# Attentions 0 and 2 of a four-layer transformer: halves in twelve slots, one maximum for each bank of 500 scores

## Chip, cores and metric

One Trainium2 chip, one of its cores. The metric is the time of one launch in device microseconds (us); lower is better.

## What is computed

Four layers, each a cross attention and a feed-forward part, on x (32 sequences of 56 rows of 128) and a context of 32 x 1500 x 96, all in float32. The change touches attentions 0 and 2: 16 heads of width 8, and every query row has its softmax over 1500 context rows. Attention 0 is

```python
q = (jnp.einsum('bld,ed->ble', x, Wq) + bq).reshape(b, l, h, dh)
kv = (jnp.einsum('bmc,ec->bme', y, Wkv) + bkv).reshape(b, m, h, 2 * dh)
k, v = (kv[..., :dh], kv[..., dh:])
att = jax.nn.softmax(jnp.einsum('blhd,bmhd->blmh', q, k) * scale, axis=2)
out = jnp.einsum('blmh,bmhd->blhd', att, v).reshape(b, l, d)
return jnp.einsum('bld,ed->ble', out, Wo) + bo
```

and attention 2 is the same without biases and with a mask over the context. Attentions 1 and 3, the feed-forward parts and the norms are outside the change.

## The kernel before, in words

Attentions 0 and 2 run the same function, `attend_turned` (L322), one after the other with other work between. In the trace their tiles are called a0m_ and a2m_. A sequence has 16 x 56 = 896 query rows; they are done in two **halves** of 448 (8 heads). With 32 sequences there are 64 halves, numbered m = 4i + h. Four halves, h = 0 to 3, are a **pair** (two sequences), and `pairs` (L378) runs 13 of the 16 pairs in a hardware loop. Every engine has its own hand-written order of a half (the five functions `half`) and its own waits on semaphores.

A half does the following, and each part works on another stage of the pipeline:

- `turned_scores` (L500): 12 blocks, one for each 125 context rows. TensorE makes the scores of the block with the context on the partitions, 125x448, in two matmuls, into one of three PSUM buffers (`ring`). ScalarE takes the exponential into `prob_t` (`exps`, L812).
- `sums` (L579): the values times the exponentials, three rounds of four blocks, each of three column groups. The third round of a half stands in the next half.
- `scores` (L561): for the half two ahead, the scores the other way round, 112 rows x 1500, in four units of three banks of 500. Only their row maxima are used, to shift the exponentials. TensorE writes a unit in three matmuls into `ps_s`, VectorE reduces the first two banks in one instruction and the third in another (`maxima`, L721). `row_shifts` and `shifts` bring the maxima into the queries' tile `qs`.
- In odd halves `keys` (L529): three matmuls of 500 columns into the ring for the sequence to come. ScalarE copies them to `k_full`, GpSimd splits each into a rounded high part `k_hi` and a low part `k_lo` (`split_keys`, L451), and SyncE spreads the parts by DMA into `ks` (`spread_keys`, L398): six DMAs for one half's heads behind the last `k_lo`, six more one half later (two more for each set with a mask row, in attention 2).
- In even halves `values` (L542): three groups of four matmuls into the ring, copied by ScalarE.
- `denominators` (L594) for the half before, then on VectorE the reciprocal (`invert`), the sum over heads of what GpSimd masked (`own_rows`), and their product (`outputs`). Once in a pair: `queries` (L626, in h = 1), whose low part VectorE makes at L719, and `project` (L638, in h = 0).

The ring is shared: 12 score blocks and 3 keys or values blocks pass through three buffers, in the order that `where` gives, so each block waits for what reads the one three places earlier:

```python
where = {("T", 0): 0, ("T", 1): 1, ("X", 0): 2, ("T", 2): 3, ("X", 1): 4, ("T", 3): 5, ("X", 2): 6}
```

A unit's first score matmul waits for the reduce of the last unit's first two banks, its third matmul for the reduce of the third bank (L571 to L573).

## Time and profile before

| | |
|---|---|
| three runs | 5204.23, 5204.16, 5198.47 us, median 5204.16 |
| profiled execution: its own time | 5194.94 us |
| its span | 5193.2 us |
| TensorE busy over the span | 4377.0 us (84%) |
| VectorE, ScalarE, GpSimd busy | 3365.8, 2280.5, 1442.8 us |
| attention 0, the halves' stage | about 214 to 1170 us |
| attention 2, the halves' stage | about 3666 to 4625 us |

A row of the timeline gives the start, the time from its first start to its last end, the line, the operation with its tiles, and how many stand together (x24). The end of a matmul is modelled and overlaps the next one's start, so costs on TensorE are read from start to start. A float32 matmul shows as two instructions, one in the faster fp32r format as one. In brackets stands how long the engine was idle before and what released it. PEclk is the granted TensorE clock as a share of 2.4 GHz.

### The profile page before, as it was taken

Reading aid. Unit: us, or ns where it says so; the run is one execution under the profiler, and the core shown is the slowest. Engines: PE = TensorE matmul, PEld = TensorE weight load, DVE = VectorE, ACT = ScalarE, POOL = GpSimd, SP = SyncE. Lnnn points to the kernel's source line nnn. Section 1 sums busy time; section 2 is a strip of 40 time slices with the busy share of each in tenths; the row PEclk is TensorE's granted clock in tenths of the full one; section 3 lists DMA queues with packets and bytes.
Section 4 is the critical chain, followed back from the end, with each engine's and each line's share of the span. In section 5 each row is a group of like instructions: output and inputs, shape, how many; then the busy total and the mean of one; then the engine's idle time right before and its main releaser. Section 6 shows DMA issues by size and latency. Waiting matters only on the chain. (4 is left out here: it accounts for less than half of the span.)

```text
span 5193.2 us, 99515 instructions
## 1 busy us (share of the span) xinstructions
PE 4377.0 (84%) x34185; PEld 3713.9 (72%) x34185; DVE 3365.8 (65%) x5857; ACT 2280.5 (44%) x4584; POOL 1442.8 (28%) x1142
## 2 busy tenths in 40 slices
PE   5399999994599999999999577788699999978684
PEld 4277777773499999999999555566477777756573
DVE  4477777766566666666666476677677777764545
ACT  0056656562234333343343254456356665644341
POOL 0234333421211011101110044456333433313320
PEclk7599999996799999999999877788799999988897
DMA  7344444430101101011101200000344444410282
GB/s 239 92 107 96 104 102 98 96 74 10 41 23 28 24 24 33 19 23 33 24 19 24 58 9 1 0 0 1 78 99 104 105 97 104 98 37 25 63 183 48
DMA packets 190679, 316.82 MB, mean 61 GB/s; under 512 B 132372, under 2 KB 140870, under 8 KB 190406
## 3 DMA queue, kind: packets, MB, share of 16 engines
q1 hardware_dynamic: 186822, 294.71, 25.3%
q10 hardware_dynamic: 3584, 18.43, 0.9%
q8 instruction: 175, 2.87, 0.2%
q14 instruction: 98, 0.80, 0.1%
HBM read 146.07 MB, written 19.54 MB: 32 GB/s over the span
## 5 line engine op out<-in xcount | busy, mean ns | idle before, releaser
L1390 ACT ACTIVATE a1m_prob<-a1m_ps_s,a1m_neg_max 128x500 f32<-128x500 f32 x672 | 406.5, 676 | 583.7 <-DVE a1m_neg_max L1326 583.7
L1245 PE MATMUL a1m_ps_o<-a1m_cn,a1m_prob_t 125*128 125x97 f32 x5376 | 638.1, 276 | 0.2 <-issue 0.2
L1245 PEld LDWEIGHTS a1m_ps_o<-a1m_cn,a1m_prob_t 125*128 125x128 f32 x5376 | 624.7, 194 | 0.4 <-issue 0.4
L1323 DVE TENSOR_REDUCE a1m_bank_max<-a1m_ps_s 128x1 f32<-128x500 f32 x672 | 455.4, 678 | 168.2 <-PE a1m_ps_s L1211 166.8
L1211 PE MATMUL a1m_ps_s<-a1m_cxt,a1m_qhi 98*128 98x500 f32 x1344 | 441.2, 409 | 20.8 <-issue 14.0
L1173 POOL TENSOR_TENSOR a1m_cxt<-a1m_raw,g_zeros 98x1500 fp32r<-98x1500 f32 x32 | 86.8, 2713 | 1286.0 <-PE a1m_ps_s L1211 1238.9
L818 ACT ACTIVATE a0m_prob_t<-a0m_ring 125x448 f32<-125x448 f32 x768 | 384.0, 546 | 108.1 <-PE a0m_ring L525 106.6
L818 ACT ACTIVATE a2m_prob_t<-a2m_ring 125x448 f32<-125x448 f32 x768 | 384.2, 546 | 106.8 <-PE a2m_ring L525 105.2
L725 DVE TENSOR_REDUCE a2m_bank_max<-a2m_ps_s 112x1 f32<-112x1000 f32 x256 | 302.5, 1182 | 160.5 <-PE a2m_ps_s L574 160.4
L725 DVE TENSOR_REDUCE a0m_bank_max<-a0m_ps_s 112x1 f32<-112x1000 f32 x256 | 302.5, 1182 | 156.6 <-PE a0m_ps_s L574 156.6
L1227 PE MATMUL a1m_ps_t<-g_ident,a1m_prob 128*125 128x128 f32 x2688 | 379.1, 278 | 0.4 <-ACT a1m_prob_t L1398 0.3
L1227 PEld LDWEIGHTS a1m_ps_t<-g_ident,a1m_prob 128*125 128x125 f32 x2688 | 352.6, 190 | 19.4 <-issue 0.5
L525 PE MATMUL a2m_ring<-a2m_qs,a2m_ks 99*125 99x224 f32 x1536 | 311.6, 312 | 9.2 <-ACT a2m_prob_t L818 8.6
L525 PE MATMUL a0m_ring<-a0m_qs,a0m_ks 99*125 99x224 f32 x1536 | 311.4, 312 | 9.1 <-ACT a0m_prob_t L818 8.3
L574 PE MATMUL a2m_ps_s<-a2m_ks,a2m_qs 97*112 97x500 f32 x768 | 248.5, 431 | 57.6 <-DMA a2m_ks<-ctx_t 41.9
L574 PE MATMUL a0m_ps_s<-a0m_ks,a0m_qs 96*112 96x500 f32 x768 | 247.5, 429 | 52.9 <-DMA a0m_ks<-a0m_k_hi 37.6
L1334 DVE COPY a1m_prob_t<-a1m_ps_t 125x512 f32<-125x512 f32 x448 | 289.2, 686 | 2.2 <-PE a1m_ps_t L1227 0.9
L1398 ACT ACTIVATE a1m_prob_t<-a1m_ps_t 125x512 f32<-125x512 f32 x224 | 134.0, 598 | 353.5 <-PE a1m_ps_t L1227 353.5
L525 PEld LDWEIGHTS a0m_ring<-a0m_qs,a0m_ks 99*125 99x125 f32 x1536 | 228.2, 190 | 81.5 <-issue 45.7
L525 PEld LDWEIGHTS a2m_ring<-a2m_qs,a2m_ks 99*125 99x125 f32 x1536 | 227.9, 190 | 81.5 <-issue 45.7
L1211 PEld LDWEIGHTS a1m_ps_s<-a1m_cxt,a1m_qhi 98*128 98x128 f32 x1344 | 238.6, 191 | 61.6 <-issue 24.7
L1342 DVE RECIPROCAL a1m_den<-a1m_ps_o 128x1 f32<-128x1 f32 x224 | 37.7, 168 | 359.9 <-PE a1m_ps_o L1245 359.9
(787 smaller groups left out, 9827.6 us busy)
## 6 DMA issues: line engine op xcount, KB each, us to landing
a0m_ks<-a0m_k_hi SPq DMA_DIRECT2D x256, 187.5 KB
a2m_ks<-a2m_k_hi SPq DMA_DIRECT2D x256, 187.5 KB
a0m_ks<-a0m_k_lo SPq DMA_DIRECT2D x128, 187.5 KB
a2m_ks<-a2m_k_lo SPq DMA_DIRECT2D x128, 187.5 KB
ctx_t<-cprep_tr ACTq DMA_DIRECT2D x32, 562.5 KB
a0m_raw<-ctx_t SPq DMA_DIRECT2D x32, 562.5 KB
...
```

Of the source, the lines that this page charges most:

```text
L525: r = pe.matmul(out[0:NK, q * hr // 2:(q + 1) * hr // 2], ks[0:kt, b, x, k * NK:(k + 1) * NK], qs[0:kt, b, x * hr // 2:(x + 1) * hr // 2], ...
L574: r = pe.matmul(ps_s[0:ur, k, 0:BK], qs[0:kr, b, at:at + ur], ks[0:kr, b, x, k * BK:(k + 1) * BK], start=True, stop=True)
L725: dve.tensor_reduce(bank_max[:, h % 2, u, 0:1], ps_s[0:ur, 0:2, 0:BK], AX.XY, ALU.max).then_inc(maxed, 1)
L818: act.activation(prob_t[:, (3 * h + k // 4) % 2, k % 4, :], ring[where["T", k] % 3][0:NK, 0:hr], ACT.Exp).then_inc(exped, 1)
L1173: pool.tensor_tensor(cxt[:, h, 0, :], raw[:, h, :], g.zeros[0:CR, 0:1].broadcast_to([CR, S]), ALU.add).then_inc(high_made[h], 1)
L1211: m = pe.matmul(ps_s[:, k, 0:BK], part[:, b, h, at], cxt[:, h, w, keys], start=(part is qhi and w == 0 and h == sequences(u)[0]), stop=(pa ...
L1227: m = pe.transpose(ps_t[(BANKS * u + k) % 2][0:NK, q * P:(q + 1) * P], prob[:, u % 2, t * NK:(t + 1) * NK], g.ident[:])
L1245: m = pe.matmul(ps_o[at, 0:CO], prob_t[:, u % 2, t, at], cn[:, h, t, :], start=(t == 0), stop=(t == KT - 1))
L1323: dve.tensor_reduce(bank_max[:, s, k:k + 1], ps_s[:, k, 0:BK], AX.X, ALU.max).then_inc(bank_maxed, 1)
L1334: dve.tensor_copy(prob_t[:, u % 2, k * GT:(k + 1) * GT, :], ps_t[(BANKS * u + k) % 2][0:NK, :].rearrange("p (t r) -> p t r", t=GT)).then_i ...
L1390: act.activation(prob[:, s, k * BK:(k + 1) * BK], ps_s[:, k, 0:BK], ACT.Exp, bias=neg_max[:, s:s + 1]).then_inc(exped, 1)
L1398: act.activation(prob_t[:, u % 2, 2 * GT:KT, :], ps_t[(BANKS * u + 2) % 2][0:NK, :].rearrange("p (t r) -> p t r", t=GT), ACT.Copy).then_in ...
```

## The change

- A half becomes twelve **slots** on TensorE. Slot k holds turned block k, one bank of the maxima's scores (bank k % 3 of unit k // 3), and in some slots one more piece: keys in slots 0, 2, 4 of odd halves, values in 2, 4, 6 of even ones, the last round of the half before in slots 1 and 3, the shifts in 3, round 0 in 6 and 7, the denominators in 8, round 1 in 9, 10, 11. Queries move to h = 0 (slot 5), the projection to h = 1 (slot 6).
- VectorE takes one maximum for each bank (12 in a half, where there were 8 reduces), and a bank's scores wait for the reduce three slots back.
- The keys' split leaves GpSimd. ScalarE rounds the keys straight from PSUM to `k_hi`, VectorE subtracts from the same PSUM buffer to `k_lo`. `k_full` goes, and the keys' next matmul waits for the last `k_lo`.
- The low part of the queries and the product of sums and reciprocals go from VectorE to GpSimd. The reciprocal is taken one half later, at a half's start, and one more half stands at the end.
- `prob_t` has three buffers instead of two. SyncE's work is as it was. No matmul is added or left out.

```diff
-    where = {("T", 0): 0, ("T", 1): 1, ("X", 0): 2, ("T", 2): 3, ("X", 1): 4, ("T", 3): 5, ("X", 2): 6}
-    for k in range(4, KT):
-        where["T", k] = k + 3
+    turns = ("T0 T1 T2 X0 T3 T4 X1 T5 T6 X2 T7 T8 T9 T10 T11", "T0 X0 T1 T2 X1 T3 T4 X2 T5 T6 T7 T8 T9 T10 T11")
+    where = {(hf, x[0], int(x[1:])): p for hf in range(2) for p, x in enumerate(turns[hf].split())}
...
-        k_full = st.sb("k_full", [P, S])
-        prob_t = st.sb("prob_t", [NK, 2, 4, hr])
-        bank_max, neg_max = st.sb("bank_max", [ur, 2, units, 2]), st.sb("neg_max", [ur, 2, units])
+        prob_t = st.sb("prob_t", [NK, 3, 4, hr])
+        bank_max, neg_max = st.sb("bank_max", [ur, 2, units, BANKS]), st.sb("neg_max", [ur, 2, units])
...
+        def asks(i, h):
+
+            return h == (1 if isinstance(i, int) and i < 0 else 0) and among(i + 1, NP)
...
+            def low_queries(i, h):
+
+                pool.wait_ge(q_rounded, i + 2)
+                if h == 0 and up(4 * i):
+                    pool.wait_ge(own_made, 4 * i)
+                low = slice(2 * qd, 3 * qd)
+                pool.tensor_tensor(qp[low, :], qf[low, :], qp[low, :].bitcast(F32), ALU.subtract).then_inc(q_split, 1)
+
+            def quotient(i, h):
+
+                m, p = 4 * i + h - 2, (h - 2) % 4
+                pool.wait_ge(reduced, m + 1)
+                pool.wait_ge(inverted, m + 1)
+                if p == 0 and up(i):
+                    pool.wait_ge(projected, i)
+                pool.tensor_tensor(av[:, groups * (p % 2):groups * (p % 2 + 1), p // 2, :],
+                                   av_sum[:].rearrange("p (x l) -> p x l", x=groups),
+                                   rec[:].rearrange("p (x l) -> p x l", x=groups), ALU.mult).then_inc(av_made, 1)
...
+                if among(m + 3, halves) and not (isinstance(m, int) and m == -3):
+                    pick_queries(m + 3, i if h == 0 else i + 1, (h + 3) // 2 % 2, (h + 3) % 2, 12 * m)
+                if among(m - 2, halves):
+                    quotient(i, h)
                 if among(m - 1, halves):
                     own_rows(m - 1, (h - 1) % 2)
-                if h % 2 and among(2 * i + h // 2 + 2, total):
-                    for c in range(BANKS):
-                        split_keys(i, h, c)
-                if among(m + 3, halves):
+                if asks(i, h):
+                    low_queries(i, h)
+                if isinstance(m, int) and m == -3:
...
+                if k == (7 if hf else 9):
+                    if x_live and hf:
+                        pe.wait_ge(k_kept, BANKS * (n + 3))
+                    elif x_live:
+                        pe.wait_ge(v_kept, 2 * BANKS * (n + 2))
                 else:
-                    v = free.get(k, 12 * m + k - 2)
+                    first = {0: -2, 1: 0, 2: 1} if hf else {0: -2, 1: -1, 2: 0}
+                    late = (8, 9, 10, 11) if hf else (10, 11)
+                    v = 12 * m + first.get(k, k - 2 if k in late else k - 1)
                     if up(v):
                         pe.wait_ge(exped, v)
-                out = ring[where["T", k] % 3]
+                out = ring[where[hf, "T", k] % 3]
...
+                if c > 0:
+                    pe.wait_ge(k_kept, BANKS * n + c)
+                elif up(m):
+                    pe.wait_ge(exped, 12 * m - 1)
+                elif m == -1:
+                    pe.wait_ge(k_kept, BANKS)
...
+                v = 12 * w + 3 * u + c - 2
+                if up(v):
+                    pe.wait_ge(maxed, v)
+                r = pe.matmul(ps_s[0:ur, c, 0:BK], qs[0:kr, b, at:at + ur], ks[0:kr, b, x, c * BK:(c + 1) * BK],
+                              start=True, stop=True)
+                r.then_inc(scored, 1)
...
+                for k in range(KT):
+                    if live:
                         turned_scores(i, h, k, x_live)
...
                     if maxima:
+                        scores(i, h, k)
+                    if x_live and hf and k in (0, 2, 4):
+                        keys(i, h, k // 2)
+                    for x in ({1: (0, 1), 3: (2,)} if hf else {1: (0, 1, 2)}).get(k, ()) if behind else ():
+                        sums(m - 1, 2 * i + h // 2 - (1 - hf), (h - 1) % 4 // 2, (h - 1) % 2, 2, x)
+                    if x_live and not hf and k in (2, 4, 6):
+                        values(i, h, k // 2 - 1)
+                    if k == 3 and among(m + 1, halves):
+                        shifts(i, h)
+                    if k == 5 and asks(i, h):
+                        queries(i)
+                    for x in {6: (0, 1), 7: (2,)}.get(k, ()) if live else ():
+                        sums(m, n, h // 2, hf, 0, x)
+                    if k == 6 and h == 1 and up(i):
+                        project(i)
+                    if k == 8 and behind:
+                        denominators(i, h)
+                    if k >= 9 and live:
+                        sums(m, n, h // 2, hf, 1, k - 9)
...
+            def low_keys(i, h, c):
+
+                n = 2 * i + h // 2 + 2
+                if c == 0 and up(n):
+                    for x in range(quads):
+                        dve.wait_ge(keys_in[x], 16 * parts * n)
+                dve.wait_ge(high_made, BANKS * n + c + 1)
+                at = slice(c * BK, (c + 1) * BK)
+                dve.tensor_tensor(k_lo[:, at], ring[where[1, "X", c] % 3][:, 0:BK], k_hi[:, at].bitcast(F32), ALU.subtract
+                                  ).then_inc(k_kept, 1)
...
-                dve.wait_ge(scored, 8 * w + 2 * u + 1)
-                dve.tensor_reduce(bank_max[:, h % 2, u, 0:1], ps_s[0:ur, 0:2, 0:BK], AX.XY, ALU.max).then_inc(maxed, 1)
-                dve.wait_ge(scored, 8 * w + 2 * u + 2)
-                dve.tensor_reduce(bank_max[:, h % 2, u, 1:2], ps_s[0:ur, 2, 0:BK], AX.X, ALU.max).then_inc(maxed, 1)
+                for c in range(BANKS):
+                    dve.wait_ge(scored, 12 * w + 3 * u + c + 1)
+                    dve.tensor_reduce(bank_max[:, h % 2, u, c:c + 1], ps_s[0:ur, c, 0:BK], AX.X, ALU.max
+                                      ).then_inc(maxed, 1)
...
+                if among(m - 2, halves):
+                    invert(m - 2)
+                if x_live:
+                    low_keys(i, h, 0)
                 unit(0)
-                if h == 1 and among(i + 1, NP):
+                if x_live:
+                    low_keys(i, h, 1)
+                unit(1)
+                if x_live:
+                    low_keys(i, h, 2)
+                if asks(i, h):
                     queries(i)
                 if live:
-                    invert(m - 1)
-                unit(1)
-                if live:
-                    outputs(i, h)
+                    sum_heads(m - 1)
...
+            def high_keys(i, h, c):
 
...
+                act.activation(k_hi[:, c * BK:(c + 1) * BK], ring[where[1, "X", c] % 3][:, 0:BK], ACT.Copy
+                               ).then_inc(high_made, 1)
...
+                for k in range(7):
+                    exps_of(k)
+                    if k in ((0, 2, 4) if hf else (2, 4, 6)):
+                        extra(k // 2 - (0 if hf else 1))
+                    if k == (3 if hf else 1) and among(m - 1, halves):
+                        keep_sums(m - 1, (h - 1) % 2)
+                    if k == 3 and among(m + 1, halves):
+                        keep_shifts(i, h)
+                if h == 1 and up(i):
                     out(i)
-                exps_of(11)
+                exps_of(7, 8, 9, 10, 11)
```

The order on TensorE at the start of half h = 3 in the loop. L574 and L583 are one bank's scores for maxima (x3: a unit), L525 and L537 a turned block, L539 and L552 keys, L608 denominators, L598 sums; ISA and REGISTER_ALU rows set up the value of a wait. Before:

```order
L574 MATMUL a0m_ps_s<-a0m_ks,a0m_qs 112x500 x3
L539 MATMUL a0m_ring<-a0m_raw,a_wk 128x500
L522 REGISTER_ALU
L525 MATMUL a0m_ring<-a0m_qs,a0m_ks 125x224 x2
L538 REGISTER_ALU
L539 MATMUL a0m_ring<-a0m_raw,a_wk 128x500
L518 ISA
L525 MATMUL a0m_ring<-a0m_qs,a0m_ks 125x224 x2
L608 MATMUL a0m_ps_m<-a0m_o_sb,a0m_sel 128x168 x3
```

and after:

```order
L583 MATMUL a0m_ps_s<-a0m_ks,a0m_qs 112x500
L552 MATMUL a0m_ring<-a0m_raw,a_wk 128x500
L537 MATMUL a0m_ring<-a0m_qs,a0m_ks 125x224 x2
L582 REGISTER_ALU
L583 MATMUL a0m_ps_s<-a0m_ks,a0m_qs 112x500
L590 REGISTER_ALU
L598 MATMUL a0m_ps_o<-a0m_prob_t,a0m_vals 32x168 x8
L537 MATMUL a0m_ring<-a0m_qs,a0m_ks 125x224 x2
L583 MATMUL a0m_ps_s<-a0m_ks,a0m_qs 112x500
L547 REGISTER_ALU
L552 MATMUL a0m_ring<-a0m_raw,a_wk 128x500
```

The three banks that stood together are one bank in each slot, with a turned block before each. Between two keys' matmuls stand two blocks, two banks and two groups of sums, where one block stood.

The order on VectorE at the start of half h = 1 in the loop. L725, L727 and L723 are the reduces, L709, L716 and L719 the queries, L748 and L745 the reciprocal. Before:

```order
L725 TENSOR_REDUCE a0m_bank_max<-a0m_ps_s 112x1
L726 REGISTER_ALU
L727 TENSOR_REDUCE a0m_bank_max<-a0m_ps_s 112x1
L708 REGISTER_ALU
L709 TENSOR_TENSOR a0m_qf<-a0m_ps_m,a_bq 96x448
L715 ISA
L716 CAST a0m_qp<-a0m_qf 96x448
L719 TENSOR_TENSOR a0m_qp<-a0m_qf,a0m_qp 32x448
L748 RECIPROCAL a0m_rec<-a0m_ps_m 128x168
```

and after:

```order
L745 RECIPROCAL a0m_rec<-a0m_ps_m 128x168
L712 ISA
L713 ISA
L715 TENSOR_TENSOR a0m_k_lo<-a0m_ring,a0m_k_hi 128x500
L722 ISA
L723 TENSOR_REDUCE a0m_bank_max<-a0m_ps_s 112x1
L722 REGISTER_ALU
L723 TENSOR_REDUCE a0m_bank_max<-a0m_ps_s 112x1
L722 REGISTER_ALU
L723 TENSOR_REDUCE a0m_bank_max<-a0m_ps_s 112x1
L713 REGISTER_ALU
L715 TENSOR_TENSOR a0m_k_lo<-a0m_ring,a0m_k_hi 128x500
```

The reciprocal stands first now, the low keys between every three reduces, and the queries have left this half.

## Rows read from the trace of the kernel before

**Rows 1.** Busy time in a stretch of attention 0: length, PE, PEld, DVE, ACT, POOL, PEclk, DMA share, GB/s

```profile
400.00:500.00 100.00, 94.64 (x996) 75.97 (x994) 74.79 (x106) 62.43 (x136) 36.10 (x34) 1.00 0.52 115
```

**Rows 2.** Timeline of PE: the shifts' transposes, one group in each half, first and last used

```profile
300.98 0.55 PE L622 MATMUL a0m_ps_m<-g_ident,a0m_shift 112*32 112x112 f32 x4
...
1115.88 0.55 PE L622 MATMUL a0m_ps_m<-g_ident,a0m_shift 112*32 112x112 f32 x4
...
3755.78 0.55 PE L622 MATMUL a2m_ps_m<-g_ident,a2m_shift 112*32 112x112 f32 x4
...
4573.02 0.55 PE L622 MATMUL a2m_ps_m<-g_ident,a2m_shift 112*32 112x112 f32 x4
```

**Rows 3.** Timeline of PE at full clock: values, turned blocks, denominators, scores, sums, shifts

```profile
691.05 1.04 PE L557 MATMUL a0m_ring<-a_wv,a0m_raw 97*125 97x128 f32 x8
691.84 0.46 PE L525 MATMUL a0m_ring<-a0m_qs,a0m_ks 99*125 99x224 f32 x2
692.14 1.02 PE L608 MATMUL a0m_ps_m<-a0m_o_sb,a0m_sel 128*128 128x168 f32 x6
692.89 0.96 PE L574 MATMUL a0m_ps_s<-a0m_ks,a0m_qs 96*112 96x500 f32 x3
693.68 1.04 PE L557 MATMUL a0m_ring<-a_wv,a0m_raw 97*125 97x128 f32 x8
...
695.08 0.97 PE L589 MATMUL a0m_ps_o<-a0m_prob_t,a0m_vals 125*32 125x168 f32 x24
695.98 0.48 PE L525 MATMUL a0m_ring<-a0m_qs,a0m_ks 99*125 99x224 f32 x2
...
696.98 0.38 PE L525 MATMUL a0m_ring<-a0m_qs,a0m_ks 99*125 99x224 f32 x2
...
697.51 0.68 PE L525 MATMUL a0m_ring<-a0m_qs,a0m_ks 99*125 99x224 f32 x4
```

**Rows 4.** The same: the projection between two turned blocks; keys, queries, keys, denominators

```profile
612.79 0.38 PE L525 MATMUL a0m_ring<-a0m_qs,a0m_ks 99*125 99x224 f32 x2
...
614.27 0.89 PE L525 MATMUL a0m_ring<-a0m_qs,a0m_ks 99*125 99x224 f32 x6
...
3851.91 1.00 PE L539 MATMUL a2m_ring<-a2m_raw,a_wk 97*128 97x500 f32 x2
...
3853.73 1.02 PE L539 MATMUL a2m_ring<-a2m_raw,a_wk 97*128 97x500 f32 x2
...
3854.80 1.02 PE L608 MATMUL a2m_ps_m<-a2m_o_sb,a2m_sel 128*128 128x168 f32 x6
```

**Rows 5.** Waits of PE from 400 to 900 us: total, times, longest

```profile
PE a0m_ps_s L574 <- DMA a0m_ks<-a0m_k_hi: 12.5, 9, 1.5
```

**Rows 6.** From the last low keys to the next half's scores: POOL, PE, and the clock

```profile
652.57 1.27 POOL L462 TENSOR_TENSOR a0m_k_lo<-a0m_k_full,a0m_k_hi 128x500 fp32r<-128x500 f32 x1
...
658.53 1.13 PE L574 MATMUL a0m_ps_s<-a0m_ks,a0m_qs 96*112 96x500 f32 x3 [1.36 <-DMA a0m_ks<-a0m_k_hi]
...
660.00:662.00 2.00, 2.00 (x11) 2.00 (x10) 1.07 (x2) 0.52 (x2) 0.00 (x0) 0.50 0.97 237
```

**Rows 7.** Timeline of DVE: a reduce of 500 and the two operations behind it

```profile
637.38 0.66 DVE L727 TENSOR_REDUCE a0m_bank_max<-a0m_ps_s 112x1 f32<-112x500 f32 x1
637.96 0.73 DVE L754 TENSOR_REDUCE a0m_av_sum<-a0m_own_o 128x168 f32<-128x504 f32 x1
```

**Rows 8.** Groups of instructions: busy us, mean ns (L761: min/median/max of one)

```profile
L748 DVE RECIPROCAL a0m_rec<-a0m_ps_m 128x168 f32<-128x168 f32 x64 | 77.3, 1207 | 95.7 <-PE a0m_ps_m L608 95.2
L1884 DVE TENSOR_TENSOR f2mm_up<-f2mm_sg,f2mm_ps_u 128x448 f32<-128x448 f32 x64 | 39.8, 622 | 76.2 <-PE f2mm_ps_w L1823 76.2
L719 DVE TENSOR_TENSOR a0m_qp<-a0m_qf,a0m_qp 32x448 fp32r<-32x448 f32 x16 | 24.9, 1557 | 0.5
L761 DVE TENSOR_TENSOR a0m_av<-a0m_av_sum,a0m_rec x64: 332/334/1083, 287.5 to 1169.3; 128x168 f32<-128x168 f32 x64
```

**Rows 9.** Timeline of PE: the first scores of half h = 0 of the first pair

```profile
260.12 1.56 PE L574 MATMUL a0m_ps_s<-a0m_ks,a0m_qs 96*112 96x500 f32 x3 [5.33 <-DMA a0m_ks<-a0m_k_hi]
```

More of the change, by code:

```diff
@@ new lines, in scores, with sums @@
+                v = 12 * w + 3 * u + c - 2
[4 more added lines that the diff above has]
+                r.then_inc(scored, 1)
+            def sums(m, n, b, hf, r, x):
+                if x == 0:
+                    pe.wait_ge(exped, 12 * m + 4 * r + 4)
+                    if r == 0:
+                        pe.wait_ge(v_kept, 2 * BANKS * (n + 1))
+                        if up(m):
+                            pe.wait_ge(o_kept, m)
+                cols = slice(x * gw, min((x + 1) * gw, hr))
+                for q in range(4):
+                    at = slice(q * qd, (q + 1) * qd)
+                    y = pe.matmul(ps_o[at, cols], vals[:, b, 4 * r + q, groups * hf + x, :], prob_t[:, r, q, cols],
+                                  start=(r == 0 and x == 0), stop=(r == 2 and x == groups - 1),
+                                  tile_position=(0, q * qd))
+                if x == groups - 1:
+                    y.then_inc(summed, 1)
```

198 lines of the change are left out of this document (45 added, 153 removed).

## The prediction

> **What bounds the kernel now.** Read first the busy times by stretch: inside attention 0 TensorE is busy 94.6 of 100 us at full clock, VectorE 74.8, ScalarE 62.4 [rows 1]. So TensorE sets the pace, and the question is how long it needs for a pair of sequences (four halves) when it never waits. Second, the timeline of TensorE gives the pair as it is. The shifts stand once in each half. From 300.98 to 1115.88 us lie 57 halves, 14.25 pairs: 57.19 us a pair in attention 0. In attention 2, from 3755.78 to 4573.02, also 57 halves: 57.35 us [rows 2].
>
> Third, the price of each piece from start to start at full clock. A values group takes 0.79 us, a turned block 0.30, the denominators 0.75, a unit's three banks 0.79, a round of sums 0.90, the shifts 0.53 less a turned block, 0.23 [rows 3]. Keys and a turned block are 1.07 (3853.73 to 3854.80), so keys 0.77; keys, block and queries are 1.82, so queries 0.75; projection and block 1.48, so the projection 1.18 [rows 4]. A pair holds 48 blocks (14.4), 16 units (12.6), 12 rounds (10.8), 6 values groups (4.7), 6 keys (4.6), 4 denominators (3.0), 4 shifts (0.9), one of queries and projection (1.9). Sum: **53.0 us of pure TensorE work**. The change keeps all of it. What it can win is the 4.2 us above that in each pair.
>
> Of those, about 1.4 is a wait for the keys' DMA, once a pair: nine times in 500 us, 12.5 us [rows 5]. The last low keys end on GpSimd at 653.84, TensorE starts the scores that need them at 658.53, 4.7 us later, having been idle for 1.36. After it the clock is granted at 0.50, the lower level of 1.2 GHz, for some 4 us [rows 6]; that doubles the cost in the pairs where it happens, not in all. The rest, some 2 us, is many waits of 0.2 to 0.5 us for maxima and exponentials.
>
> **The new half, slot by slot.** Time 0 is the start of an odd half on TensorE. Prices as above: block plus bank 0.56, keys 0.77, a third of a round 0.30.
>
> VectorE comes from the last half. Its last bank is ready at about -0.1; its reduce (0.66 [rows 7]) and the three small operations of the shifts, some 0.2 each, end at 1.1, the reciprocal (1.21, which the next overlaps a little) at 2.25 [rows 8]. Then the first low keys. No row shows this operation. The nearest is L1884, also one PSUM and one SBUF operand: 622 ns for 448 columns, so about 0.68 for 500 and 0.62 to the next start [rows 8]. The far end is L719, 1.56 us with both operands in SBUF [rows 8]; below the nearest row it can't go, with more columns. I take 0.62. A reduce of 500 costs 0.58 to the next start, though it lasts 0.66 [rows 7].
>
> So the first low keys are done at 2.9, three reduces at 4.6, the second low keys at 5.2. TensorE reaches the second keys' matmul at 0.56 + 0.77 + 0.56 + 0.60 + 0.56 = 3.05, after 2.9. The third it reaches at 3.05 + 0.77 + 0.56 + 0.30 + 0.23 + 0.56 = 5.5, after 5.2. Neither waits. The reduces of slots 3 to 5 end at 7.5 (the bank of slot 5 is written at 6.9), the third low keys at 8.1. Block 7 needs these. In h = 3 TensorE is there at 7.9 and waits 0.3; in h = 1 the projection stands before, so it isn't late. From slot 8 on VectorE (sum over heads at 8.85, then a reduce each 0.58) is ahead of the bank three slots on. Half h = 3 takes 13.0 for 12.7 of work, h = 1 takes 13.9. In even halves VectorE has no low keys (12 x 0.58, reciprocal 1.13, sum over heads 0.75, the small operations 0.6 and, in h = 0, some 1.1 for the queries: 10.5 of 13.6) and I find nobody late. ScalarE keeps its work, 62% of a 14.2 us half or 9 us [rows 1]. GpSimd loses the split, of which one low part alone takes 1.27 us [rows 6], and gains two small operations at places where it idled; if they cost 1 us each, the product still ends by 4 us of its half, and the projection in slot 6 needs it at 8.
>
> The walk gives 53.3 us a pair. It leaves out small lags, so 53.3 is one bound. The other is that the 2 us of small waits stay: 55.0. I take 53.85, nearer the walk, since one place was late in it, by 0.3.
>
> **The DMA wait.** Last low keys at 8.1, plus the 4.7 that the row shows, is 12.8; the next half starts at 13.0 and its first bank after a block, at 13.3. The wait goes, with 0.5 to spare, and with it the fall of the clock. This is the tightest step. SyncE's queue isn't changed, and the six DMAs for the other heads need only be there a half later.
>
> **Edges.** Before the loop the first half h = 0 waits 5.33 us for keys [rows 9], behind a split that GpSimd does in series. The new order has those low keys some 5 to 6 us earlier. I take 6 us from each attention (bounds 2 and 9), and add 1 us each for the half that is added at the end, whose reciprocal comes later.
>
> **The sum.** Attention 0: (57.19 - 53.85) x 14.25 = 47.6. Attention 2: (57.35 - 53.85) x 14.25 = 49.9. Edges 12 less 2. Together -107.5 us. The profiled execution took 5194.9, so 5087.4. The median of the three runs is 9.2 above that execution; I carry half of this: **5092 us**, 2.2% under the median.
>
> **A rule against the split of the reduces.** The row shows that the operation behind a 500 reduce starts after 0.58 us, before its 0.66 is over [rows 7]. The Trainium skill (VectorE: DVE Perf Modes, the section on the TRN2 errata) gives 120 cycles plus the columns for one instruction from PSUM, and says that many small tiles pay the fixed part each time. By it a reduce of 500 is an estimated 646 ns, and the three of a unit cost 0.13 us more than the two did. The 0.66 agrees; whether the fixed part can overlap when each reduce has its own wait is the rival "full price" below.
>
> **Rivals.**
>
> *Full price (0.10).* Each reduce holds VectorE for its 0.66, 0.08 more. Six stand before the third low keys: these come 0.5 later, block 7 of h = 3 waits 0.8, and the keys land 0.5 later, just in time. 0.55 us more a pair, 28.5 pairs: 5108.
>
> *The DMA wait stays (0.15).* If the low keys end 0.8 later than in my walk, or the DMAs take longer with the mask rows of attention 2, there is a wait of up to 1.4 again, and the clock's fall behind it at 1.6 in half of the pairs: 53.85 + 1.4 + 0.8 = 56.05. Against now 16 + 19 + 10: 5155. For it: 0.5 us to spare is little. Against: it takes several lags together.
>
> *The waits change places (0.08).* TensorE now asks for a maximum in each slot and for VectorE before two keys' matmuls and block 7. If each pair still loses 4 us in small waits, only the edges are won, or nothing: 5185 to 5205, say 5195.
>
> *VectorE becomes the bound in odd halves (0.09), slower.* If the low keys cost what L719 did, 1.56, and the reduces 0.68: first low keys at 3.8, second keys' matmul 0.8 late, second low keys at 7.4 and the third keys' matmul 2 late, third low keys at 11.2, block 7 two to three late. VectorE then has 12 x 0.68 + 3 x 1.56 + 0.75 + 0.6 + 1.13 = 15.3 of its own in an odd half, and with the chain it comes to 16.0. A pair is 32.0 + 26.5 = 58.5, 1.2 more than now, 28.5 times, less some gain at the edges: 5225. It decides from about 1.4 us for each low keys. For it: L719 is the only subtraction of a high part in this stage. Against: L761, also with two SBUF operands, takes 0.33 or 1.08, by whether GpSimd works beside it [rows 8], so L719's time is contention, and here one operand is in PSUM. The Trainium skill (SBUF — State Buffer, on the two sides of SBUF) says that a VectorE operation with two SBUF inputs and a GpSimd operation lock each other out; by that rule this subtraction is free of it, and the estimate stays 0.62 us.
>
> **How the numbers follow.** My forecast has 0.58. Its own bounds: 53.3 a pair and 9 us at each edge give 5063; 55.0 and 2 us give about 5133. With the full price, all within these, 0.68. The range must reach to the DMA wait, 5155 and some spread: **5062 to 5165**. Outside are the waits that change places, the slower case and the ends. A measurement here tells 0.2% (10 us) from no change. Faster by more: 0.58 + 0.10 + 0.15 and a part of 0.08, 0.86. Within: 0.05. Slower: 0.09.
>
> **What would show it.** In the timeline of TensorE, the shifts of four halves 53.3 to 54.5 us apart. PEclk at 1.00 through both stages, no wait of L583 for a DMA in the loop. Low keys (L715) at 0.68 us, reduces (L723) x768 in each attention at 0.67. TensorE's largest waits: block 7 (L537) for L715 in h = 3. VectorE busy about 10% more in the stage, GpSimd half. I am wrong if L583 still waits for the keys' DMA once a pair, if the keys' matmul (L552) waits for L715, if L715 is above 1 us, or if the prices of rows 3 grow now that the pieces are mixed finer.

## The result, and the profile after

The changed kernel takes 5177.41 us (median of five runs, 5167.87 to 5178.85), the kernel before 5202.98 in the same job: a ratio of 0.9955, with a 95% interval of 0.9943 to 0.9967. It is faster, by 0.45%, where 2.2% was forecast, and it lies above the range. Its profiled execution took 5177.4 with a span of 5175.7, 17.5 us less than the one before.

The busy times by stretch, of the kernel before (whose stretch 400:500 is in [rows 1]) and of the change:

```profile
core 0: us, PE busy (x) PEld busy (x) DVE busy (x) ACT busy (x) POOL busy (x), PEclk, DMA share, GB/s
600.00:700.00 100.00, 94.64 (x974) 76.72 (x967) 73.06 (x103) 59.55 (x131) 34.66 (x32) 0.98 0.50 112
700.00:800.00 100.00, 95.06 (x933) 76.02 (x932) 72.73 (x102) 59.07 (x127) 39.91 (x37) 0.97 0.39 86
```

```profile
400.00:500.00 100.00, 99.58 (x986) 72.01 (x979) 77.95 (x134) 63.44 (x134) 19.62 (x23) 1.00 0.52 112
600.00:700.00 100.00, 99.79 (x990) 72.32 (x983) 77.25 (x133) 62.89 (x134) 19.62 (x23) 1.00 0.50 111
700.00:800.00 100.00, 99.59 (x964) 70.34 (x963) 78.45 (x135) 62.77 (x131) 19.65 (x23) 1.00 0.44 94
```

TensorE no longer idles, and its clock no longer falls. All that it still waits for in 400:900, from the waits of TensorE, after the change (us in total, times, longest us):

```profile
PE a0m_ring L537 <- DVE a0m_k_lo L715: 1.8, 9, 0.2
```

The waits of [rows 5] are gone; this one was named ahead, at its place and nearly with its size. And VectorE's new operations cost what was forecast (groups by line, in 400:900, mean ns in the last but one column):

```profile
L723 DVE TENSOR_REDUCE a0m_bank_max<-a0m_ps_s 112x1 f32<-112x500 f32 x425 | 275.2, 671 | 96.9 <-PE a0m_ps_s L583 96.9
L715 DVE TENSOR_TENSOR a0m_k_lo<-a0m_ring,a0m_k_hi 128x500 fp32r<-128x500 f32 x51 | 34.4, 675 | 3.4 <-ACT a0m_k_hi L834 3.2
```

Yet a pair is hardly shorter. The shifts, which answer to [rows 2], again 57 halves apart in each attention (timeline of TensorE: start us, us; the last rows are cut off by the window):

```profile
294.90 0.55 PE L634 MATMUL a0m_ps_m<-g_ident,a0m_shift 112*32 112x112 f32 x4
...
1103.59 0.46 PE L634 MATMUL a0m_ps_m<-g_ident,a0m_shift 112*32 112x112 f32 x3
...
3740.47 0.55 PE L634 MATMUL a2m_ps_m<-g_ident,a2m_shift 112*32 112x112 f32 x4
...
4549.15 0.37 PE L634 MATMUL a2m_ps_m<-g_ident,a2m_shift 112*32 112x112 f32 x2
```

808.7 us for 14.25 pairs: 56.75 us, where it was 57.19 and 57.35 and 53.85 was forecast. An engine that is busy for 99.6 of 100 us at full clock has hardly a wait left to win, so **the same matmuls take longer**: some 56.5 us a pair, where 53.0 was their time in the old order. The timeline of TensorE after the change shows where:

```profile
699.93 0.39 PE L583 MATMUL a0m_ps_s<-a0m_ks,a0m_qs 96*112 96x500 f32 x1
700.25 0.49 PE L598 MATMUL a0m_ps_o<-a0m_prob_t,a0m_vals 125*32 125x168 f32 x8
700.67 0.48 PE L537 MATMUL a0m_ring<-a0m_qs,a0m_ks 99*125 99x224 f32 x2
700.99 0.40 PE L583 MATMUL a0m_ps_s<-a0m_ks,a0m_qs 96*112 96x500 f32 x1
701.32 0.40 PE L598 MATMUL a0m_ps_o<-a0m_prob_t,a0m_vals 125*32 125x112 f32 x8
701.64 0.48 PE L537 MATMUL a0m_ring<-a0m_qs,a0m_ks 99*125 99x224 f32 x2
701.96 0.39 PE L583 MATMUL a0m_ps_s<-a0m_ks,a0m_qs 96*112 96x500 f32 x1
702.18 1.00 PE L552 MATMUL a0m_ring<-a0m_raw,a_wk 97*128 97x500 f32 x2
...
703.24 0.39 PE L583 MATMUL a0m_ps_s<-a0m_ks,a0m_qs 96*112 96x500 f32 x1
703.56 0.78 PE L598 MATMUL a0m_ps_o<-a0m_prob_t,a0m_vals 125*32 125x168 f32 x16
704.26 0.48 PE L537 MATMUL a0m_ring<-a0m_qs,a0m_ks 99*125 99x224 f32 x2
...
708.43 0.39 PE L583 MATMUL a0m_ps_s<-a0m_ks,a0m_qs 96*112 96x500 f32 x1
708.66 0.38 PE L537 MATMUL a0m_ring<-a0m_qs,a0m_ks 99*125 99x224 f32 x2
708.87 0.40 PE L583 MATMUL a0m_ps_s<-a0m_ks,a0m_qs 96*112 96x500 f32 x1
```

Read from start to start. A bank ahead of sums takes 0.32 (699.93 to 700.25), ahead of keys 0.22 (701.96 to 702.18), ahead of a turned block 0.23 (708.43 to 708.66). A turned block behind sums takes 0.32 (700.67 to 700.99), behind a bank 0.21 (708.66 to 708.87). A third of a round takes 0.42 alone (168 columns) or 0.32 to 0.33 (112 columns); two thirds together take 0.70, and a whole round 0.90 [rows 3]. So the second 168-column third adds 0.28, the 112-column third 0.19 to 0.20, and 0.14 is a fixed part of the block. It isn't the wait for the exponentials: of a round's thirds only the first has one, and the first third of this round takes 0.42 too (699.19 to 699.61). A block of sums thus carries **0.09 ahead of it, 0.14 in it and 0.10 behind it, 0.33 us**. Before there were 12 such blocks in a pair; the new order cuts the same sums into 26 (6 in an even half, 7 in an odd one). The weight loads (PEld) in the same places, and those of the shifts in the next half:

```profile
702.61 0.18 PEld L537 LDWEIGHTS a0m_ring<-a0m_qs,a0m_ks 99*125 99x125 f32 x1 [0.23 <-issue]
703.03 0.19 PEld L537 LDWEIGHTS a0m_ring<-a0m_qs,a0m_ks 99*125 99x125 f32 x1 [0.23 <-issue]
703.13 0.18 PEld L583 LDWEIGHTS a0m_ps_s<-a0m_ks,a0m_qs 96*112 96x112 f32 x1
703.55 0.44 PEld L598 LDWEIGHTS a0m_ps_o<-a0m_prob_t,a0m_vals 125*32 125x32 f32 x16 [0.24 <-issue]
704.26 0.29 PEld L537 LDWEIGHTS a0m_ring<-a0m_qs,a0m_ks 99*125 99x125 f32 x2 [0.27 <-ACT a0m_prob_t L816]
...
719.14 0.50 PEld L634 LDWEIGHTS a0m_ps_m<-g_ident,a0m_shift 112*32 112x32 f32 x4
719.35 0.55 PE L634 MATMUL a0m_ps_m<-g_ident,a0m_shift 112*32 112x112 f32 x4
```

The load for the bank (703.13) runs 0.11 ahead of its matmul (703.24), behind the turned block. The load for the sums (703.55) comes only with its matmul (703.56), and so does the load of the turned block behind them (704.26). It is tempting to put this down to the change from wide weights to 32 columns and back, but two rows speak against the width alone. The shifts have 32 columns too and stand behind a bank, and their load runs 0.21 ahead (719.14 to 719.35). And the turned block behind keys, with no change to 32 columns, has its load only 0.02 ahead (702.61, its matmul at 702.63). Behind a bank the loads of keys (701.96, matmul 702.18), values (717.81, 718.03) and shifts run ahead and those of the sums don't; in the code the sums alone take four places side by side in the array (`tile_position`). Whether that is the reason was not tested.

The Trainium skill (TensorE: Matmul & The Clock Gate, in Part 3 on packing, "What overlaps and what doesn't") says that a weight load overlaps matmuls in flight only where their groups of rows differ; ahead of it, under "The mechanism", it also lets one go into a background weight buffer. The trace differs from the first and not from the second: the bank's load at 703.13 and the turned block before it (weights of 96 and 99 rows, both from row 0 on) do overlap. So how the price comes about stays open; that it belongs to the block of sums is what the experiments test.

### The profile page after: what moved, and what is told of

Read it like the earlier page. It is cut to its first block and busy times, and to the rows that moved or that the text cites. A ratio compares the mean times of both kernels' runs of the same rounds, so it can differ in the third digit from the quotient of the medians.

```text
span 5175.7 us, 100191 instructions
## 1 busy us (share of the span) xinstructions
PE 4455.7 (86%) x34185; PEld 3610.9 (70%) x34185; DVE 3426.4 (66%) x6401; ACT 2316.2 (45%) x4584; POOL 1100.8 (21%) x918
## 5 line engine op out<-in xcount | busy, mean ns | idle before, releaser
L723 DVE TENSOR_REDUCE a0m_bank_max<-a0m_ps_s 112x1 f32<-112x500 f32 x768 | 496.8, 671 | 184.1 <-PE a0m_ps_s L583 183.7
L723 DVE TENSOR_REDUCE a2m_bank_max<-a2m_ps_s 112x1 f32<-112x500 f32 x768 | 497.1, 671 | 183.1 <-PE a2m_ps_s L583 182.8
L816 ACT ACTIVATE a0m_prob_t<-a0m_ring 125x448 f32<-125x448 f32 x768 | 408.3, 544 | 226.6 <-PE a0m_ring L537 224.6
L816 ACT ACTIVATE a2m_prob_t<-a2m_ring 125x448 f32<-125x448 f32 x768 | 408.4, 545 | 225.4 <-PE a2m_ring L537 223.5
L537 PE MATMUL a0m_ring<-a0m_qs,a0m_ks 99*125 99x224 f32 x1536 | 383.9, 332 | 4.8 <-DVE a0m_k_lo L715 3.3
L537 PE MATMUL a2m_ring<-a2m_qs,a2m_ks 99*125 99x224 f32 x1536 | 383.6, 332 | 4.8 <-DVE a2m_k_lo L715 3.2
L537 PEld LDWEIGHTS a0m_ring<-a0m_qs,a0m_ks 99*125 99x125 f32 x1536 | 241.7, 187 | 134.7 <-issue 78.4
L537 PEld LDWEIGHTS a2m_ring<-a2m_qs,a2m_ks 99*125 99x125 f32 x1536 | 241.5, 187 | 134.5 <-issue 78.1
L583 PE MATMUL a2m_ps_s<-a2m_ks,a2m_qs 97*112 97x500 f32 x768 | 308.7, 405 | 7.0 <-DMA a2m_ks<-ctx_t 4.8
L583 PE MATMUL a0m_ps_s<-a0m_ks,a0m_qs 96*112 96x500 f32 x768 | 308.5, 405 | 6.9 <-DMA a0m_ks<-a0m_k_hi 4.7
```

Source lines behind the costliest of these rows:

```text
L537: r = pe.matmul(out[0:NK, q * hr // 2:(q + 1) * hr // 2], ks[0:kt, b, x, k * NK:(k + 1) * NK], qs[0:kt, b, x * hr // 2:(x + 1) * hr // 2], ...
L583: r = pe.matmul(ps_s[0:ur, c, 0:BK], qs[0:kr, b, at:at + ur], ks[0:kr, b, x, c * BK:(c + 1) * BK], start=True, stop=True)
L723: dve.tensor_reduce(bank_max[:, h % 2, u, c:c + 1], ps_s[0:ur, c, 0:BK], AX.X, ALU.max).then_inc(maxed, 1)
L816: act.activation(prob_t[:, k // 4, k % 4, :], ring[where[h % 2, "T", k] % 3][0:NK, 0:hr], ACT.Exp).then_inc(exped, 1)
```

## The experiments

All times are medians; ratios are to the kernel before, run in the same job. Where runs of different jobs are compared, go by the ratios. The edits are shown without their indentation, shortened where three dots stand. "Pair" is the mean over the 10 to 12 whole pairs between 380 and 1060 us of each profiled execution, by the shifts' starts. By this measure before is 57.42 (384.67 to 1016.33, 11 pairs) and the change 56.70 (394.45 to 1018.13, 11).

| run | blocks of sums a pair | us | ratio, interval | pair |
|---|---|---|---|---|
| before | 12 | | 1 | 57.42 |
| the change | 26 | 5177.4 | 0.9955 (0.9943 to 0.9967) | 56.70 |
| e1_whole_rounds | 12 | 5074.7 | 0.9754 (0.9735 to 0.9772) | 53.24 |
| e1_one_round | 18 | 5119.0 | 0.9850 (0.9833 to 0.9866) | 54.86 |
| e3_more_cuts | 32 | 5260.0 | 1.0116 (1.0099 to 1.0133) | 59.29 |
| e2_before_cut | 24 | 5320.1 | 1.0245 (1.0224 to 1.0266) | 61.03 |
| e4_max_alone | 12 | 5184.4 | 0.9966 (0.9951 to 0.9981) | 57.44 |
| e5_two_reduces | 26 | 5195.8 | 0.9986 (0.9976 to 0.9995) | 57.11 |
| e11_before_later | 12 | 5118.5 | 0.9849 (0.9830 to 0.9868) | 55.17 |
| e6_joined | 8 | 5072.2 | 0.9750 (0.9731 to 0.9769) | 52.93 |
| e7_low_early | 12 | 5070.1 | 0.9747 (0.9728 to 0.9766) | 53.26 |
| e8_scores_later | 8 | 5021.8 | 0.9669 (0.9648 to 0.9690) | 51.52 |
| e9_all_joined | 4 | 5013.0 | 0.9649 (0.9622 to 0.9676) | 51.29 |
| e10_low_sooner | 4 | 5005.7 | 0.9635 (0.9618 to 0.9652) | 51.31 |

### Is it the blocks of sums?

**Whole rounds in the new order.**

```
-  for x in ({1: (0, 1), 3: (2,)} if hf else {1: (0, 1, 2)}).get(k, ()) if behind else ():
+  for x in ((0, 1, 2) if k == 1 and behind else ()):
       sums(m - 1, 2 * i + h // 2 - (1 - hf), (h - 1) % 4 // 2, (h - 1) % 2, 2, x)
...
-  for x in {6: (0, 1), 7: (2,)}.get(k, ()) if live else ():
+  for x in ((0, 1, 2) if k == 6 and live else ()):
       sums(m, n, h // 2, hf, 0, x)
...
-  if k >= 9 and live:
-      sums(m, n, h // 2, hf, 1, k - 9)
+  for x in ((0, 1, 2) if k == 10 and live else ()):
+      sums(m, n, h // 2, hf, 1, x)
```

> The change, with each round of sums in one block again (at slots 1, 6 and 10), 12 blocks of sums in a pair where the change has 26. Theory A (each block of sums has a fixed price, which the profile after the change puts at 0.24 to 0.34 us: a bank ahead of sums 0.32 for 0.23, a third alone 0.42 where it adds 0.28 in a longer block, and the turned block behind sums 0.32 for 0.22 behind a bank): 14 blocks fewer are 3.3 to 4.8 us a pair, 95 to 140 us in all, so about 5040 to 5085 us and a pair of 52 to 53.5 us. Rival B (the price of the finer order lies in turned blocks and banks that take turns, not in the sums): 5177 as the change, a pair still 56.7. Rival C (the longer blocks of sums starve VectorE and ScalarE and waits come back): a pair above 54.5, with waits of L583 for maxima or L537 for exponentials, over 5110.

Measured: 5074.66 us, a pair of 53.24. Theory A holds and B falls: turned blocks and banks take turns as before, only the sums' cuts are gone. The pair is what the prediction's walk gave for an order without waits, 53.3, but by luck: single banks are 1.6 us cheaper than in the walk, and the delays below and dearer values groups ahead of sums cost as much. Fourteen blocks at 0.33 would be 4.6 us, and 3.46 came. Most of the rest is a new delay in odd halves (timeline of TensorE in this run):

```profile
438.16 0.40 PE L583 MATMUL a0m_ps_s<-a0m_ks,a0m_qs 96*112 96x500 f32 x1
438.66 1.11 PE L552 MATMUL a0m_ring<-a0m_raw,a_wk 97*128 97x500 f32 x2
439.21 0.77 PE L537 MATMUL a0m_ring<-a0m_qs,a0m_ks 99*125 99x224 f32 x2
```

The bank ahead of the third keys' matmul takes 0.50 for 0.22, the keys 0.55 for 0.45, 0.37 in each of the two odd halves, 0.74 a pair. TensorE now comes to the keys too early; why is found further down. The second keys of h = 3 take 0.10 to 0.12 more in the same way. And the first bank of h = 0, where the old order waited for the keys' DMA, comes 0.39 behind its turned block (525.83 to 526.22) and takes 0.32, where 0.22 and 0.23 are usual: some 0.27. With these three the 4.6 us are found again.

**One round whole.** Only the last change of the diff above, round 1.

> The change, with round 1 alone in one block (slot 10), 18 blocks of sums in a pair. Theory A: 8 fewer, 1.9 to 2.7 us a pair, 54 to 78 us in all: 5100 to 5123, and eight fourteenths of what the run with all rounds whole gains. Rival B: no change, 5177. Rival C: less than half of theory A's gain.

Measured: 5119.04, a pair of 54.86. Eight of the fourteen cuts gone give 1.84 of the 3.46 us a pair, 0.53 for the 0.57 that equal blocks would give.

**More cuts.**

```
-  for x in ({1: (0, 1), 3: (2,)} if hf else {1: (0, 1, 2)}).get(k, ()) if behind else ():
+  for x in ({1: (0,), 2: (1,), 3: (2,)} if hf else {1: (0, 1, 2)}).get(k, ()) if behind else ():
...
-  for x in {6: (0, 1), 7: (2,)}.get(k, ()) if live else ():
+  for x in {6: (0,), 7: (1,), 8: (2,)}.get(k, ()) if live else ():
```

> The change, with round 0 in three blocks (slots 6, 7, 8) and round 2 in three in odd halves (slots 1, 2, 3): 32 blocks of sums in a pair, 6 more. Theory A: 1.4 to 2.0 us a pair more, 40 to 58 us in all: 5217 to 5235, slower than the kernel before the change. Rival B: 5177, since turned blocks and banks take turns as they did.

Measured: 5259.97, a pair of 59.29, 2.6 more. That is 0.43 a block and above what either theory gave. Some 0.3 of the 2.6 is a longer wait at block 7 (of e3_more_cuts, the waits of TensorE in 400:900), since its last sums no longer stand ahead of it:

```profile
PE a0m_ring L537 <- DVE a0m_k_lo L715: 4.0, 8, 0.5
```

The rest is 0.38 a block. The new blocks stand beside keys and denominators too. In this run's timeline the denominators take 0.85 behind sums and 0.74 behind a bank, the same step as for a turned block; but keys take 1.04 ahead of sums (460.73 to 461.76), where they add 0.77 ahead of a turned block. Two of the six new blocks stand behind keys.

**The cut in the old order.** (`sums` takes the thirds that it is to do; `last_round` is round 2 of the half before.)

```
   turned_of(0, 1)
-  if among(m - 1, halves):
-      sums(m - 1, (h - 1) % 4 // 2, (h - 1) % 2, 2)
+  last_round((0, 1))
   unit(0)
+  last_round((2,))
...
   turned_of(4, 5)
-  round_of(0)
+  round_of(0, (0, 1))
   turned_of(6)
+  round_of(0, (2,))
...
-  round_of(1)
+  round_of(1, (0, 1))
   unit(3)
+  round_of(1, (2,))
```

> The kernel before the change, with its last third of each round of sums moved behind one more block or unit, so 24 blocks of sums in a pair where it has 12, and nothing else of the change. Theory A: 12 more at 0.24 to 0.34, 2.9 to 4.1 us a pair, 80 to 115 us if nothing of it lies in its waits of 4.2 us a pair: 5285 to 5320; with half of it in those waits about 5250. Rival B: 5203 as before.

Measured: 5320.05, a pair of 61.03: 3.6 us more for 12 blocks, 0.30 each. The waits changed both ways in 400:900, that for the keys' DMA from 12.5 to 8.5 us, that for the maxima from 4.8 to 6.5, and the clock was granted at 0.975 for 0.981 over the pairs, so the 0.30 is a net figure. The price belongs to the cut in either order, and the four runs give 0.23 to 0.43 a block, around the 0.33 read from the timeline.

### What the parts of the change are worth

**The maxima alone, in the old order.**

```
-  dve.tensor_reduce(bank_max[..., 0:1], ps_s[0:ur, 0:2, 0:BK], AX.XY, ALU.max)
-  dve.tensor_reduce(bank_max[..., 1:2], ps_s[0:ur, 2, 0:BK], AX.X, ALU.max)
+  for c in range(BANKS):
+      dve.tensor_reduce(bank_max[..., c:c + 1], ps_s[0:ur, c, 0:BK], AX.X, ALU.max)
```

(A bank's scores then wait for the reduce of their own bank, as in the change.)

> The kernel before the change with the maxima of a unit taken in three operations, one a bank, and nothing else of the change. VectorE pays 3 x 0.58 a unit where it paid 1.20 + 0.58, next to nothing. Theory A (a part that only takes waits away, and most of these lay in the order): some of the waits of L574 for maxima go, up to 1 us a pair, so 5175 to 5203. Rival (this part alone brings most of what the change won): about 5180. Rival (more operations cost VectorE their full 0.67, 0.13 a unit, 2 us a pair of which the chain of waits sees half): 5215 to 5230.

Measured: 5184.38, about 18 us less (interval 10 to 25). The waits of TensorE in 400:900, of the kernel before and of this run:

```profile
PE a0m_ps_s L574 <- DMA a0m_ks<-a0m_k_hi: 12.5, 9, 1.5
PE a0m_ps_s L574 <- DVE a0m_bank_max L725: 4.8, 9, 0.5
PE a0m_ring L525 <- ACT a0m_prob_t L818: 4.4, 23, 0.2
```

```profile
PE a0m_ps_s L574 <- DMA a0m_ks<-a0m_k_hi: 12.1, 9, 1.4
PE a0m_ring L525 <- ACT a0m_prob_t L817: 5.2, 26, 0.2
```

The wait for maxima is gone, 0.5 once a pair. The pair hardly shortened all the same: over 57 halves it is 57.07 for 57.19 in attention 0 and 57.28 for 57.35 in attention 2, under 3 us in all. In the profiled execution (21.7 us shorter than that of the kernel before) most of the gain lies elsewhere: 5.6 us ahead of the first shifts, 6.8 between the two attentions' shifts and 2.6 behind the last, where most of the code is untouched. So what the 18 us are isn't shown; that three operations for two don't make the kernel slower is.

**The maxima undone, in the new order.** The same lines the other way round.

> The change with the maxima of a unit in two operations as before, one over two banks (1.21 us) and one over the third. The first bank of the next unit then waits for an operation that can start only when the second bank is full: 1.2 to 1.4 us after it, while TensorE reaches it after two turned blocks and a bank, 0.75 us, plus what stands between. Theory A (maxima a bank are what lets the fine order run without waits): waits of 0.2 to 0.6 us for maxima at about half of the 16 units, 2 to 5 us a pair, 60 to 140 us in all: 5235 to 5315. Rival (there is enough between the slots): 5177, no wait for maxima.

Measured: 5195.77, a ratio 0.3 points above that of the change, some 16 us; the pair is 0.4 longer (12 us in 28.5 pairs). Both forecasts miss: it is not free, and it costs under a third of the least that theory A gave. The waits are too short for the list, which shows none for maxima. In both orders this part is worth about 0.3%, but only in the new one does the pair show it.

**The DMA wait alone, in the old order.**

```
-  unit(0)
+  if hf:
+      unit(0)
   extra(0)
   turned_of(2)
+  if not hf:
+      unit(0)
```

> The kernel before the change, with the first unit of scores of each even half behind the first values group and the turned block 2, where it stood ahead of both. 1.1 us of other work then stand ahead of the scores that wait for the keys' DMA (12.5 us in 500 before). If that wait and the fall of the clock behind it cost the old order what the prediction gave them, 1.4 and 0.8 us a pair: a pair near 55.5 and about 5145. If the wait only hid others (VectorE gets its first unit 1.1 us later and is late for the next): a pair of 57, 5190 to 5203.

Measured: 5118.53, a pair of 55.17, so 2.25 us a pair less, where the prediction gave the DMA wait 1.4 and the clock's fall 0.8. The waits of TensorE in 400:900 and the stretch 700:800 of this run:

```profile
PE a0m_ps_s L574 <- DVE a0m_bank_max L728: 4.8, 9, 0.5
PE a0m_ring L525 <- ACT a0m_prob_t L821: 4.1, 21, 0.2
PE a0m_ps_o L589 <- ACT a0m_prob_t L821: 2.9, 9, 0.3
PE a0m_ps_s L574 <- DMA a0m_ks<-a0m_k_hi: 0.3, 2, 0.2
```

```profile
700.00:800.00 100.00, 97.27 (x990) 77.99 (x989) 77.17 (x107) 62.27 (x135) 36.47 (x34) 1.00 0.47 107
```

12.5 us of DMA wait became 0.3, and the granted clock 1.00 where it was 0.97. Moving one unit in even halves gives three times what the whole change gives.

### How far the blocks can be joined

**Rounds 1 and 2 in one block.**

```
-  for x in ((0, 1, 2) if k == 1 and behind else ()):
-      sums(m - 1, 2 * i + h // 2 - (1 - hf), (h - 1) % 4 // 2, (h - 1) % 2, 2, x)
+  for r, x in [(r, x) for r in (1, 2) for x in range(groups)] if k == 1 and behind else ():
+      sums(m - 1, 2 * i + h // 2 - (1 - hf), (h - 1) % 4 // 2, (h - 1) % 2, r, x)
...
-  for x in ((0, 1, 2) if k == 10 and live else ()):
-      sums(m, n, h // 2, hf, 1, x)
```

> The run with whole rounds, with rounds 1 and 2 in one block at slot 1 of the next half: 8 blocks of sums in a pair where that run has 12 and the change 26. Theory A, now with 0.33 us for a block of sums (0.135 in the block, 0.09 on the bank ahead of it, 0.10 on the turned block behind it): 4 fewer, 1.3 us a pair, 38 us in all: about 5037. Rival C (a block of 1.7 us starves VectorE and ScalarE, and TensorE waits for maxima or exponentials behind it): 5060 to 5100.

Measured: 5072.16, no change against whole rounds (5074.66). The reason is neither theory's, but the rival of the prediction that had lost its place (the waits of TensorE in 400:900):

```profile
PE a0m_ps_s L583 <- DMA a0m_ks<-a0m_k_hi: 11.2, 10, 1.2
```

The halves are now shorter than the road of the low keys, from VectorE through the DMA to the next half's first bank.

**That bank later.**

```
-  if maxima:
+  if maxima and (hf or k > 1):
       scores(i, h, k)
...
+  if maxima and not hf and k == 1:
+      scores(i, h, 0)
+      scores(i, h, 1)
```

> The run with rounds 1 and 2 joined, with the first bank of scores of each even half taken behind the second turned block and that joined block of sums, where it stood ahead of both. In that run TensorE waits for the keys' DMA once a pair again (11.2 us in 500), since its halves end sooner, and its pair is 52.9. Theory A (the joining does pay 1.3 us a pair, and this wait ate it): 1.9 us of other work now stand ahead of the bank, the wait goes, and a pair is 51.6 to 51.9, so 5035 to 5045. Rival (what is put off comes back as a wait for maxima, since VectorE has nothing to do for 1.9 us): 5060 to 5075.

Measured: 5021.83, a pair of 51.52, with no wait of TensorE in the list for 400:900. The joining had paid; the DMA wait had eaten it. Of the gain of 1.7 a pair against whole rounds, 1.3 is the price of four blocks. The other 0.4 is two of the delays named there: the 0.27 at the first bank of h = 0, which now stands elsewhere, and the 0.10 to 0.12 at the second keys of h = 3, which take 0.45 again.

**All rounds in one block**, with `prob_t` of four buffers in place of three and round 0 moved to slot 1 of the next half too.

> The same, with all three rounds of sums in one block at slot 1 of the next half, and a fourth buffer for the exponentials: 4 blocks of sums in a pair where the run before it has 8. Theory A (0.33 us for each block): 1.3 us a pair less than the run before it, 37 us in all, about 5000 to 5010, and a pair of 50.3 to 50.7. Rival C (a block of 2.5 us leaves VectorE with its three banks done and ScalarE with nothing, and both then lag behind turned blocks and banks of 0.45 us a slot): no faster than the run before it, with waits for maxima or exponentials.

Measured: 5012.96, a pair of 51.29. Of the 1.3 forecast 0.2 came, and the intervals of the two runs overlap. That is nearly rival C's number, but not its mechanism, since the wait is neither for maxima nor for exponentials. In whole rounds 0.90 us of sums had stood at slot 6, ahead of block 7, which needs the third low keys. Without them (waits of TensorE in 400:900):

```profile
PE a0m_ring L537 <- DVE a0m_k_lo L714: 9.1, 10, 0.9
```

**Two tries on VectorE's order.** In whole rounds the second low keys were taken ahead of the third reduce of the half:

```
-  unit(0)
+  unit(0, (0, 1) if x_live else range(BANKS))
   if x_live:
       low_keys(i, h, 1)
+      unit(0, (2,))
```

> The run with whole rounds, with the second low keys on VectorE moved ahead of the third reduce of the half. In that run the banks ahead of keys' matmuls take 0.50 for 0.23 and the second group of keys 0.55 for 0.45 in odd halves, about 0.4 us each of the two, which theory A puts down to keys that wait for the low keys of the group before. Then 0.5 to 0.8 us a pair go, 15 to 24 us: 5050 to 5060. Rival (these places wait for something else, or VectorE is only as far as it was one step later): 5074, no change.

Measured: 5070.10, a pair of 53.26, no change. The timeline of VectorE in this run, and of ScalarE and TensorE, tells that the chain sets it and not the order:

```profile
437.83 1.11 PE L552 MATMUL a0m_ring<-a0m_raw,a_wk 97*128 97x500 f32 x2
438.98 0.59 ACT L835 ACTIVATE a0m_k_hi<-a0m_ring 128x500 fp32r<-128x500 f32 x1 [0.65 <-PE a0m_ring L552]
439.59 0.68 DVE L715 TENSOR_TENSOR a0m_k_lo<-a0m_ring,a0m_k_hi 128x500 fp32r<-128x500 f32 x1 [0.65 <-ACT a0m_k_hi L835]
440.33 1.11 PE L552 MATMUL a0m_ring<-a0m_raw,a_wk 97*128 97x500 f32 x2
```

VectorE idles 0.65 for the high part, and the next keys' matmul starts as the low part ends, 2.50 us after the one before. Neither ScalarE nor VectorE had other work in the way: both had idled for 0.65. All three keys of a half go through the same buffer of the ring, so they can't follow each other faster in this kernel.

The same with the third low keys, in the run with all rounds joined (they stand ahead of the third reduce of unit 1):

> The run with all rounds joined, with the third low keys on VectorE moved ahead of the last reduce of the second unit. In that run block 7 (L537) waits for them 9.1 us in 500, 0.9 once a pair. If VectorE's order sets them, about 0.5 us a pair goes, 14 us: 5000. If the chain of keys' matmul (1.1), high part (0.59) and low part (0.68) sets them, as it did for the second low keys: no change, 5013.

Measured: 5005.73, with an interval that overlaps that of the run without it, and a pair of 51.31 as there. The wait for low keys fell, from 9.1 to this:

```profile
PE a0m_ring L537 <- DVE a0m_k_lo L714: 5.1, 10, 0.5
```

The half that gains 0.4 at block 7 loses as much by its end (its last bank takes 0.56 for 0.23), in waits too short for the list. Its median is the lowest of the study, 3.65% under the kernel before. It can't be told apart from e9_all_joined, and its interval touches that of e8_scores_later too. All three are clearly faster than the change and than the kernel before.

## Why the prediction was wrong

Forecast 5092, measured 5177.4: 85 us. A pair is 56.75 where 53.85 was taken, 2.9 over 28.5 pairs, 83 us. The edges gave 3 us where 10 were taken, 7 more. The 4.6 us that I added for the median against one execution didn't come, since here the execution and the median agree. Together 85.

- **What bounds the kernel: right.** TensorE paced it, and 53.0 us a pair was its work in the old order. The run with whole rounds reaches 53.24 with the new order.
- **The failed step, a mis-sized term: "a third of a round 0.30".** I took the block of 0.90 [rows 3] for three equal thirds and then laid the thirds out singly, at 0.30 each, with a turned block and a bank at 0.56 around them. Measured, a third alone is 0.42 or 0.33, with 0.09 on the bank ahead and 0.10 on the turned block behind. 14 more blocks at 0.33 are 4.6 us a pair. Banks taken singly give back 1.6 (48 at 0.23, where 0.79 for three is 0.26), and 53.0 + 4.6 - 1.6 = 56.0, of the 56.7 measured. Of the rest 0.2 is the wait at block 7, and a values group directly ahead of sums takes up to 1.07 for 0.79, twice a pair.
- **The sentence that the change keeps all of the work** was true of the instructions and false of their time. The last line of the prediction named it ("if the prices of rows 3 grow now that the pieces are mixed finer"), but it got no chance and no price, though each price was a distance between two neighbours and the neighbours changed.
- **The waits: right.** All but 0.2 of the 4.2 us went. The DMA wait and the clock's fall were priced at 2.2 a pair, and e11_before_later, which takes away only these, gains 2.25. That they stay gone was the "tightest step": when three of the four halves got 0.3 to 0.4 us shorter than with whole rounds, in e6_joined, the wait came back.
- **VectorE: right.** Low keys 675 ns (taken 680), reduces 671 ns, block 7 of h = 3 waits 0.2 (taken 0.3). The rival of the full price didn't occur: e4_max_alone has three reduces a unit and isn't slower. The Trainium skill's fixed part for each PSUM instruction (VectorE: DVE Perf Modes, the section on the TRN2 errata) fits the duration, an estimated 646 ns for the 671 measured; it doesn't add up between reduces that follow each other. VectorE is busy 5% more in 400:900 (389.2 us for 370.1), not 10%. GpSimd's 187.7 became 97.6, half, as forecast.
- **The edges: the starts won what was taken, the ends lost more.** In attention 0 the shifts at 300.98 come at 294.90, 6.1 us sooner, as taken (6). From the last projection of attention 0 to the counted shifts of attention 2 it is 9.7 us less. What was mis-sized is the end, 1 us in the prediction (the last projections of attention 0, before and after):

```profile
1169.66 1.61 PE L644 MATMUL a0m_ps_m<-a0m_av,a_wo 128*128 128x112 f32 x12 [2.23 <-DVE a0m_av L761]
```

```profile
1164.05 2.90 PE L654 MATMUL a0m_ps_m<-a0m_av,a_wo 128*128 128x112 f32 x12 [2.54 <-POOL a0m_av L470]
```

From the last shifts counted in attention 0 (1115.88 and 1103.59) to these it was 53.8 us and is 60.5: 6.7 more, and 9.2 more in attention 2 (51.3 and 60.5). Behind that the program is 2.8 shorter. Together that makes the 3 us. With whole rounds the two ends are still 3.7 and 6.6 longer than before, so a part of the loss is the cut sums; that the rest is the half added at the end was not tested.

- **Two slips that didn't matter.** The fast end of the forecast's own bounds, 5063, comes out at 5070 by its own rule (53.3 a pair, 9 us an edge less 1, plus 4.6). And the walk frees the keys' buffer by VectorE's work alone and leaves out the road from the keys' matmul over ScalarE to the low part, 2.50 us. In the change nothing waits for it; with whole rounds it is the 0.37 in each odd half.
- **The rival that came nearest in time**, waits that change places (5195), was wrong in its mechanism: there were no waits to be found.
